# The experts' first bias: broadcast rows added by VectorE in place of a one-hot product

## The chip, the cores and the metric

One NeuronCore of a Trainium2 chip runs the whole program. The metric is the device time of one execution in microseconds (us), lower is better.

## The reference, cut to what matters

One block of a transformer over x of 4 x 512 tokens, 512 wide, all in float32: a modulated layer norm and attention with 16 heads, then a second modulated layer norm and a mixture of experts. The change lies in the routed experts, of which there are 16; each token goes to the two with the highest affinity.

```python
def _experts_all(x, g, gb, w1, b1, w2, b2):
    y = jax.nn.gelu(jnp.einsum('bsd,edf->bsef', x, g) + gb, approximate=False)
    y = y * (jnp.einsum('bsd,edf->bsef', x, w1) + b1)
    return jnp.einsum('bsef,efd->bsed', y, w2) + b2
aff = jax.nn.sigmoid(jnp.einsum('bsd,de->bse', x, wa))
topk_p, topk_i = jax.lax.top_k(aff, K)
topk_p = topk_p / jnp.sum(topk_p, axis=-1, keepdims=True)
...
return x + shared + routed
```

Here d is 512, f is 256, e is 16 and K is 2. The first bias of an expert is gb (256 numbers, for the gate half) and b1 (256, for the up half); b2 is the second bias.

## The kernel before

The program runs attention first, then the function `stage_ffn`, all engines side by side with semaphores between them. In `stage_ffn` the shared experts and the router are worked out for three of the four batches; then the tokens, sorted by expert, are written to the DRAM table `xs_d`, padded so that each expert owns whole blocks of 128 rows. There are 47 such blocks (`NBLK`). The block loop runs over them in order; unneeded ones at the end are worked like the others, as blocks of the last expert. After it come the shared experts of the last batch and the combination of the results.

Each engine has its own copy of the block loop, the function `step`, driven by `blocks` (line 1439: four blocks written out, a hardware loop over groups of four, and the rest written out). The order of instructions within `step` is the order on that engine. In block k:

- TensorE (line 2137) transposes the next block's x (`trans`, line 2100), then multiplies block k's x with the first weights (`gated`: 12 products at lines 2116 to 2118, each 128 x 128 by 512 columns, gate half and up half side by side, since the numbers are split into a high and a low part). Product 13, line 2124, multiplies the one-hot table `oh` of the block's expert with the table `bs[:, 0]` of all experts' first biases. Then `out` works the previous block's second weights (six products at lines 2132 to 2134, and one with `bs[:, 1]` for the second bias, line 2135), and then the transposition of the activated values waits for VectorE (semaphore `em`, line 2148).
- ScalarE: the high part of the next x (line 1699), `one_hot` (line 1695), the gelu of the gate half from PSUM into `y2` (line 1722, waits for `fo`, which line 2124 raises), the high part of the transposed result (line 1726).
- VectorE: the low part of the next x (line 1893), the product of the up half and `y2` (line 1917, waits for the gelu, semaphore `eg`), the previous block's result to SBUF (line 1899), a low part (line 1921).
- SP issues DMAs on its own queue: the x of the block four later (`load_x`, line 1489) once the transposition has freed one of four buffers, and the previous block's result (`store`, line 1545) after line 1899, from two buffers. Each moves 256 KB.
- POOL loads expert weights into rings of three (`expert`, lines 1602 to 1613). For expert e it waits until all blocks of the experts up to e - 3 are done (`lead[e - 2]`, semaphore `oo`), issues the first weights (2 MB, line 1606) and the second (1 MB, line 1608) on its queue, and waits for both to land before it turns to expert e + 1. The experts 0 to 2 are loaded by SP ahead of the loop, so there are 13 such loads.

Ahead of the loop the tables `bs` are filled once: SP loads each bias twice into `braw` (lines 1511 to 1514), VectorE clears `bs` (line 1889), ScalarE copies the high part (lines 1703, 1704) and VectorE makes the low part (line 1905).

Of the kernel before, what the change touches and what calls it, by code (L numbers as in the profile page):

```python
# [6 lines left out]
ALU = mybir.AluOpType  # L7
# [12 lines left out]
P = 128  # L20
# [33 lines left out]
class Kernel:  # L54


    def __init__(self, nc, ctx, ins, out):
        self.nc, self.ctx, self.out = nc, ctx, out
        self.ins = ins
        self.sems = []  # L60
        d = lambda name, shape, dt: nc.dram_tensor(name, shape, dt, kind="Internal").ap()
        self.mod_d = d("mod_d", [B, VECS * D], F32)
        self.wqk_d = d("wqk_d", [H, P, 2, DC, P], F32)
        self.hT_d = d("hT_d", [B, P, DC, 2, S], F32)
        self.cT_d = d("cT_d", [B, P, 2, S], F32)
        self.kpe_d = d("kpe_d", [B, P, 2, S], F32)
        self.c_d = d("c_d", [B, P, TB, 2, P], F32)
        self.qpe_d = d("qpe_d", [B, H * HALF // P, P, P // HALF, S], F32)
        self.mhl_d = d("mhl_d", [H // 2, P, 2, 2, D], F32)
        self.w1s_d = d("w1s_d", [NE, P, DC, 2, 2 * F], F32)  # L70
        self.w2s_d = d("w2s_d", [NE, P, FC, 2, D], F32)
        self.base_d = d("base_d", [B, TB, P, D], F32)
        self.sum_d = d("sum_d", [B, TB, P, D], F32)
        self.h2_d = d("h2_d", [B * S, D], F32)
        self.xs_d = d("xs_d", [NBLK * PB, D], F32)
        self.y_d = d("y_d", [NBLK * PB, D], F32)
        self.ident = self.sb("ident", [P, P], F32)
# [1255 lines left out]
def stage_ffn(K, N):  # L1333
# [10 lines left out]
    with ExitStack() as ctx:  # L1344
# [16 lines left out]
        with ExitStack() as own:  # L1361
            xT = sb("s_xT", [P, 2, 2, DC, PB], F32R, own)
            eT = sb("s_eT", [P, 2, 2, FC, PB], F32R, own)
            bs = sb("s_bs", [P, 2, 2 * F], F32R, own)
        at = sb("s_at", [P, NA, D], F32)
        bst = lt[0:2 * SH, 0:F]
        bT = sb("s_bT", [P, FC, 2 * SH], F32)
# [16 lines left out]
        bt = N.acc  # L1384
        small = N.rows[:, 0, 0:NS]
        trif = N.rows[:, 1, 0:P]
        braw = N.rows[0:48, 2:4]
        xg = N.rows
        free = N.t[:, :, :].rearrange("p t n -> p (t n)")
        wide = lambda n: free[:, n * NT * E:(n + 1) * NT * E].rearrange("p (t e) -> p t e", e=E)  # L1390
# [36 lines left out]
        x_in, tr, x_hi, x_lo = many("x_in", XS), sem("tr"), sem("x_hi"), sem("x_lo")  # L1427
        bs_zero, bs_hi, bs_ok, oh_ok = sem("bs_zero"), sem("bs_hi"), sem("bs_ok"), sem("oh_ok")
        fo, eg, em, et, e_hi, e_lo = sem("fo"), sem("eg"), sem("em"), sem("et"), sem("e_hi"), sem("e_lo")
        step_e, step_p = sem("step_e"), sem("step_p")  # L1430
        oo, yo_ok, y_out = sem("oo"), sem("yo_ok"), many("y_out", 2)
        r_in, s_in, g4_in = many("r_in", NT), many("s_in", LAST - 1), sem("g4_in")
        a_ok, cch, o_ok, o_out = sem("a_ok"), sem("cch"), sem("o_ok"), many("o_out", NA)
# [29 lines left out]
        with nc.Block() as block:  # L1463

            @block.sync
            def _(sp):
# [17 lines left out]
                def keep(b):  # L1484
                    sp.wait_ge(base_ok, b * TB + TB)
                    sp.dma_start(K.sum_d[b].rearrange("t p n -> p t n"), bt[:, :, :]).then_inc(bt_out, 16)

                def load_x(k, u):
                    sp.dma_start(xg[:, u], K.xs_d[bass.ds(k * PB, PB), :]).then_inc(x_in[u], 16)

# [18 lines left out]
                sp.dma_start(row[:, 0:1], K.ins["c_row"]).then_inc(c_in, 16)  # L1509
                sp.dma_start(trif, K.ins["c_const"][2]).then_inc(c_in, 16)  # L1510
                for p in (0, 32):
                    for n, (name, o) in enumerate((("rgb", 0), ("rb1", F))):
                        sp.dma_start(braw[p:p + E, 0, o:o + F], K.ins["L0_ffn_" + name]).then_inc(br_in, 16)
                    sp.dma_start(braw[p:p + E, 1], K.ins["L0_ffn_rb2"]).then_inc(br_in, 16)
                keep(0)
                gbs(1)
                sp.wait_ge(bt_out, 16)
# [13 lines left out]
                sp.wait_ge(tab_ok, 1)  # L1531
                load_x(0, 0)
                load_x(1, 1)
                sp.wait_ge(bs_ok, 1)
                load_x(2, 2)
                load_x(3, 3)
# [2 lines left out]
                sp.wait_ge(sh_o, LAST * TB)  # L1539
                for e in (1, 2):  # L1540
                    weights(None, ring2[:, e], e, None, pre2_in[e])

                def store(k, v):
                    sp.wait_ge(yo_ok, k + 1)
# [2 lines left out]
                def step(j, u):  # L1547
                    k = j * XS + u
                    if left(j, u, XS):
                        sp.wait_ge(tr, k + 1)  # L1550
                        load_x(k + XS, u)
                    if past(j, u, 1):
                        store(k - 1, (u + 1) % 2)

                blocks(sp, step)

# [78 lines left out]
            def _(act):  # L1635
# [61 lines left out]
                def x_high(k, u):  # L1697
# [1 line left out]
                    nc.scalar.activation(xT[:, u % 2, 0], px[:, :].rearrange("p (c n) -> p c n", c=DC), ACT.Copy).then_inc(x_hi, 1)  # L1699

                act.wait_ge(bs_zero, 1)
                act.wait_ge(br_in, 96)
                nc.scalar.activation(bs[0:E], braw[0:E], ACT.Copy)
                nc.scalar.activation(eT[32:32 + E].rearrange("p u s f n -> p (u s f n)"), braw[32:32 + E].rearrange("p a n -> p (a n)"),
                                     ACT.Copy).then_inc(bs_hi, 1)
                act.wait_ge(tab_ok, 1)
                one_hot(0, 0)
                one_hot(1, 1)
# [2 lines left out]
                def step(j, u):  # L1711
                    k = j * XS + u
                    if left(j, u, 1):
                        if past(j, u, 1):
                            act.wait_ge(fo, k)
                        x_high(k + 1, u + 1)
                    if past(j, u, 2):
                        act.wait_ge(oo, k - 1)
                    if left(j, u, 2):
                        one_hot(k + 2, (u + 2) % XS)  # L1720
                    act.wait_ge(fo, k + 1)
                    nc.scalar.activation(y2[:, u % 2], pg[:, u % 2, 0, 0:F], ACT.Gelu).then_inc(eg, 1)
                    act.wait_ge(et, k + 1)
                    if not past(j, u, 1):
                        act.wait_ge(bs_ok, 1)
                    nc.scalar.activation(eT[:, u % 2, 0], py.rearrange("p (f n) -> p f n", f=FC), ACT.Copy).then_inc(e_hi, 1)
# [20 lines left out]
            def _(dve):  # L1747
# [138 lines left out]
                    y_low(2, m)  # L1886
                for b in range(B):
                    dve.wait_ge(xs_out[b], 16 * TB * TOP)
                v.memset(bs[:, :, :].bitcast(U32), 0).then_inc(bs_zero, 1)

                def x_low(k, u):
                    dve.wait_ge(x_hi, k + 1)
# [8 lines left out]
                for t in range(TB):  # L1901
                    update(2, t)
                    if t == 0:
                        dve.wait_ge(bs_hi, 1)
                        tt_(bs[32:32 + E].rearrange("p a n -> p (a n)"), braw[32:32 + E].rearrange("p a n -> p (a n)"),
                            eT[32:32 + E].rearrange("p u s f n -> p (u s f n)").bitcast(F32), ALU.subtract).then_inc(bs_ok, 1)
                    if t == 2:
                        x_low(0, 0)
                for u in range(2):
# [2 lines left out]
                def step(j, u):  # L1912
                    k = j * XS + u
                    if left(j, u, 1):
                        x_low(k + 1, u + 1)
                    dve.wait_ge(eg, k + 1)
                    tt_(y2[:, u % 2], pg[:, u % 2, 0, F:2 * F], y2[:, u % 2], ALU.mult).then_inc(em, 1)
                    if past(j, u, 1):
                        rows(k - 1, (j * 2 + (u - 1) // 2) * 16 + 16, u + 1)
                    dve.wait_ge(e_hi, k + 1)  # L1920
                    tt_(eT[:, u % 2, 1], py.rearrange("p (f n) -> p f n", f=FC), eT[:, u % 2, 0].bitcast(F32),
                        ALU.subtract).then_inc(e_lo, 1)
# [35 lines left out]
            def _(pe):  # L1958
# [150 lines left out]
                def gated(k, u, e, s):  # L2109

                    ahead = None
                    pe.wait_ge(landed1, e)
                    pe.wait_ge(x_lo, k + 1)
                    w = lambda c, i: ring1[:, bass.ds(s, 1), c, i].rearrange("p a n -> p (a n)")
                    for c in range(DC):
                        nc.tensor.matmul(pg[:, u % 2, 0], xT[:, u % 2, 0, c], w(c, 0), start=c == 0, stop=False)  # L2116
                        nc.tensor.matmul(pg[:, u % 2, 0], xT[:, u % 2, 0, c], w(c, 1), start=False, stop=False)  # L2117
                        nc.tensor.matmul(pg[:, u % 2, 0], xT[:, u % 2, 1, c], w(c, 0), start=False, stop=False)  # L2118
                        if c == 1 and k + 1 < NBLK:
                            ahead = expert(k + 1)  # L2120
                        elif c == 2 and k + 1 < NBLK:
                            ahead = (ahead, place(k + 1))
                    pe.wait_ge(oh_ok, k + 1)
                    nc.tensor.matmul(pg[:, u % 2, 0], oh[:, u], bs[:, 0], start=False, stop=True).then_inc(fo, 1)
                    return ahead

                def out(k, u, e, s):
                    pe.wait_ge(landed2, e)
                    pe.wait_ge(e_lo, k + 1)
                    w = lambda f, i: ring2[:, bass.ds(s, 1), f, i].rearrange("p a n -> p (a n)")  # L2130
                    for f in range(FC):
                        nc.tensor.matmul(po[:, u % 2], eT[:, u % 2, 0, f], w(f, 0), start=f == 0, stop=False)  # L2132
                        nc.tensor.matmul(po[:, u % 2], eT[:, u % 2, 0, f], w(f, 1), start=False, stop=False)
                        nc.tensor.matmul(po[:, u % 2], eT[:, u % 2, 1, f], w(f, 0), start=False, stop=False)  # L2134
                    nc.tensor.matmul(po[:, u % 2], oh[:, u], bs[:, 1], start=False, stop=True).then_inc(oo, 1)

                def step(k, e, s, old):
                    j, u = k // XS, k % XS
# [90 lines left out]
```

## Time and profile before

| | |
|---|---|
| time, median of 3 runs | 1440.58 us (1440.45 to 1441.32) |
| the profiled execution's own time | 1440.44 us |
| its span, first to last instruction | 1438.7 us |
| mean granted TensorE clock | 0.981 |
| TensorE busy | 1354.2 us, 94% of the span |
| VectorE busy | 830.1 us, 58% |
| ScalarE busy | 671.7 us, 47% |
| POOL busy | 388.8 us, 27% |

The shares are means over all stages. The block loop lies between about 1124 and 1381 us of the span. A matmul is listed with its whole time in the pipeline, while the next one starts earlier, so the distance between two starts is what one costs. PEld is TensorE's weight load, which overlaps. SPq and POOLq are the sequencers of SP and POOL, which issue DMAs. In brackets behind a row stands how long the engine was idle before it and what ended that.

### The profile page before, as it was taken

How to read it: one execution, taken by the hardware profiler on the slowest of the kernel's cores; microseconds unless marked ns; L12 is line 12 of the kernel's file. 1: busy time of each engine (PE TensorE's matmuls, PEld its weight loads, DVE VectorE, ACT ScalarE, POOL GpSimd, SP SyncE). 2: the span in 40 equal slices, each digit the busy share in tenths (PEclk: the TensorE clock that was granted, in tenths of full speed). 3: DMA queues.
4: the chain of work that ended last, by engine and by line, in shares of the span. 5: the costliest groups of instructions: out<-in, count | busy, mean ns of one | idle time of the engine just before them, and what ended most of it. 6: DMA issues, size and time to landing. Idle time of an engine off the chain costs nothing. (4 is left out here: it accounts for less than half of the span.)

```text
span 1438.7 us, 23329 instructions
## 1 busy us (share of the span) xinstructions
PE 1354.2 (94%) x7060; PEld 1138.9 (79%) x7060; DVE 830.1 (58%) x1710; ACT 671.7 (47%) x1551; POOL 388.8 (27%) x309
## 2 busy tenths in 40 slices
PE   6899987999999999999999999996999899998993
PEld 3666776888888888888888888885887787887872
DVE  5787754655666666566766666654464444443448
ACT  3333426666666566666667666661322232332322
POOL 0343562100003091030740204604735000000035
PEclk9999999999999999999999999997999999999997
DMA  9999867998887668686799766855459588888357
GB/s 291 381 378 342 321 249 252 354 319 306 296 317 265 223 225 310 218 307 202 275 368 358 236 205 225 294 204 198 180 180 355 193 330 300 328 303 313 120 168 271
DMA packets 172842, 394.21 MB, mean 274 GB/s; under 512 B 23848, under 2 KB 81260, under 8 KB 160736
## 3 DMA queue, kind: packets, MB, share of 16 engines
q1 hardware_dynamic: 155520, 297.04, 59.8%
q0 software_dynamic: 17248, 96.22, 17.8%
q8 instruction: 42, 0.69, 0.2%
q14 instruction: 32, 0.26, 0.1%
HBM read 245.84 MB, written 146.83 MB: 273 GB/s over the span
## 5 line engine op out<-in xcount | busy, mean ns | idle before, releaser
L1112 ACT ACTIVATE a_pr<-a_pr,a_stat 128x128 f32<-128x128 f32 (+3 forms) x256 | 142.0, 555 | 114.2 <-DVE a_stat L1185 113.8
L1282 PEld LDWEIGHTS a_psY<-a_pT,a_cv 128*128 128x128 f32 x768 | 124.0, 189 | 15.6 <-issue 2.1
L1282 PE MATMUL a_psY<-a_pT,a_cv 128*128 128x256 f32 (+2 forms) x768 | 134.5, 324 | 1.9 <-DVE a_pT L1204 1.9
L1185 DVE CUSTOM_DVE_ANT_0 a_pr<-a_psS,f_mask 128x128 f32<-128x128 f32 (+3 forms) x256 | 114.7, 486 | 30.0 <-PE a_psS L1270 29.2
L1118 ACT ACTIVATE a_pr<-a_pr,a_stat 128x128 f32<-128x128 f32 (+3 forms) x256 | 122.3, 550 | 0.0
L1128 ACT ACTIVATE a_oT<-a_psY 128x512 fp32r<-128x512 f32 x64 | 38.2, 597 | 154.5 <-PE a_psY L1282 154.5
L102 PE MATMUL a_psX<-a_hT,a_wqk 128*128 128x512 f32 (+1 forms) x256 | 101.4, 396 | 7.7 <-issue 3.9
L1215 DVE TENSOR_TENSOR n_acc<-a_psZ,n_acc 128x512 f32<-128x512 f32 x125 | 86.4, 691 | 36.3 <-PE a_psZ L104 34.7
L1199 DVE TENSOR_TENSOR a_oT<-a_psY,a_oT 128x512 fp32r<-128x512 f32 x64 | 44.2, 691 | 108.0 <-ACT a_oT L1128 108.0
L103 PE MATMUL a_psX<-a_hT,a_wqk 128*128 128x512 f32 (+1 forms) x256 | 101.1, 395 | 0.0
L104 PE MATMUL a_psX<-a_hT,a_wqk 128*128 128x512 f32 (+1 forms) x256 | 100.8, 394 | 0.0
L102 PE MATMUL a_psZ<-a_mh,a_oT 128*128 128x512 f32 x250 | 98.6, 394 | 0.8 <-issue 0.8
L103 PE MATMUL a_psZ<-a_mh,a_oT 128*128 128x512 f32 x250 | 98.5, 394 | 0.0
L104 PE MATMUL a_psZ<-a_mh,a_oT 128*128 128x512 f32 x250 | 98.4, 394 | 0.0
L1194 DVE SCALAR_TENSOR_TENSOR a_qT<-a_psX,a_qT 128x512 fp32r<-128x512 f32 x64 | 44.3, 692 | 88.2 <-ACT a_qT L1122 88.2
L1208 DVE TENSOR_TENSOR a_ws<-a_rw,a_ws 128x768 fp32r<-128x768 f32 x72 | 75.4, 1047 | 27.4 <-ACT a_ws L1138 27.0
L1266 PE MATMUL a_psS<-a_cT,a_qT 128*128 (+3 forms) x256 | 88.1, 344 | 1.7 <-DVE a_qT L1194 1.7
L2116 PE MATMUL s_pg<-s_ring,s_xT 128*128 x188 | 79.2, 421 | 5.6 <-POOLq L1611 5.6
L1204 DVE TENSOR_TENSOR a_pT<-a_psT,a_pT 128x512 fp32r<-128x512 f32 x128 | 81.9, 681 | 2.2 <-ACT a_pT L1133 2.2
L1267 PE MATMUL a_psS<-a_cT,a_qT 128*128 (+3 forms) x256 | 82.8, 323 | 0.0
L1270 PE MATMUL a_psS<-a_kpe,a_qpe 128*128 (+3 forms) x256 | 82.7, 323 | 0.0
L1268 PE MATMUL a_psS<-a_cT,a_qT 128*128 (+3 forms) x256 | 82.7, 323 | 0.0
(317 smaller groups left out, 3429.9 us busy)
## 6 DMA issues: line engine op xcount, KB each, us to landing
w1s_d<-a_ws SPq DMA_DIRECT2D x72, 512.0 KB, 3.5
a_wqk<-wqk_d SPq DMA_DIRECT2D x64, 512.0 KB, 5.2
a_mh<-mhl_d SPq DMA_DIRECT2D x32, 1024.0 KB, 5.3
s_ring<-w1s_d POOLq DMA_DIRECT2D x13, 2048.0 KB, 9.1
w2s_d<-a_ws SPq DMA_DIRECT2D x72, 256.0 KB, 4.0
qpe_d<-p_qs SPq DMA_DIRECT2D x16, 1024.0 KB, 5.1
a_rw<-in_L_ffn_rw SPq DMA_DIRECT2D x128, 128.0 KB, 3.6
a_qpe<-qpe_d SPq DMA_DIRECT2D x64, 256.0 KB, 3.3
```

The costliest lines, as they stand in the source:

```text
L102: nc.tensor.matmul(out, sh, mh, start=n == 0, stop=False)
L103: nc.tensor.matmul(out, sh, ml, start=False, stop=False)
L104: last = nc.tensor.matmul(out, sl, mh, start=False, stop=n == len(pairs) - 1)
L1112: nc.scalar.activation(pr[i], pr[i], ACT.Exp, bias=nmax[:, i:i + 1], scale=-1.0, accum_out=rsum[:, i:i + 1]).then_inc(ex, 1)
L1118: nc.scalar.activation(pr[i], pr[i], ACT.Copy, scale=rinv[:, i:i + 1]).then_inc(nr, 1)
L1185: nc.vector.tensor_tensor_reduce(out=pr[i], in0=score[i][:, 0:w], in1=mask[:, S - w:S], scale=-1.0, scalar=3e38, op0=ALU.add, op1=ALU.min, ...
L1215: nc.vector.tensor_tensor(acc[:, t], src, acc[:, t], ALU.add).then_inc(ac, 1)
L1266: nc.tensor.matmul(out, qT[:, 0, q], k_(cT, 0), start=True, stop=False)
L1267: nc.tensor.matmul(out, qT[:, 0, q], k_(cT, 1), start=False, stop=False)
L1268: nc.tensor.matmul(out, qT[:, 1, q], k_(cT, 0), start=False, stop=False)
L1270: nc.tensor.matmul(out, qpe[:, u, q], k_(kpe, 1), start=False, stop=True).then_inc(sc, 1)
L1282: m = nc.tensor.matmul(psY[:, q0:S], cv[:, j, cs], pT[:, ps, o:o + w], start=n == 0, stop=n == 11)
```

## The change

The two first biases are copied side by side into a new DRAM table `b1_d` (16 rows of 512). For each block, SP reads the block's expert and loads its row of `b1_d` into all 128 partitions of one of two buffers (256 KB a block): one buffer is new, the other is `gbr`. The load of block k + 2 is issued after the two adds of block k and after the store of block k - 1. VectorE adds the gate half of the products and the bias into `y2`, then the up half and its bias in place in PSUM; the gelu takes `y2` and writes it; then come the product and the rest as before. The product at line 2124 is gone, and `fo` is raised by the last product with x. The table `bs` keeps only the second bias, and the wait for `oh_ok` moves to the product at line 2135.

```diff
@@ -72,6 +72,7 @@
         self.h2_d = d("h2_d", [B * S, D], F32)
+        self.b1_d = d("b1_d", [E, 2 * F], F32)
         self.xs_d = d("xs_d", [NBLK * PB, D], F32)
@@ -1361,7 +1362,8 @@
             eT = sb("s_eT", [P, 2, 2, FC, PB], F32R, own)
-            bs = sb("s_bs", [P, 2, 2 * F], F32R, own)
+            bs = sb("s_bs", [P, D], F32R, own)
+            own_b = sb("s_b1", [P, 2 * F], F32, own)
         at = sb("s_at", [P, NA, D], F32)
@@ -1384,7 +1386,8 @@
         trif = N.rows[:, 1, 0:P]
-        braw = N.rows[0:48, 2:4]
+        braw = N.rows[0:48, 2]
+        b1 = [own_b[:, :], gbr[:, :]]
         xg = N.rows
@@ -1427,7 +1430,8 @@
         fo, eg, em, et, e_hi, e_lo = sem("fo"), sem("eg"), sem("em"), sem("et"), sem("e_hi"), sem("e_lo")
-        step_e, step_p = sem("step_e"), sem("step_p")
+        step_e, step_p, step_b = sem("step_e"), sem("step_p"), sem("step_b")
+        b1_out, b1_in, bg_ok, bu_ok = sem("b1_out"), many("b1_in", 2), sem("bg_ok"), sem("bu_ok")
         oo, yo_ok, y_out = sem("oo"), sem("yo_ok"), many("y_out", 2)
@@ -1484,6 +1488,10 @@
                     sp.dma_start(K.sum_d[b].rearrange("t p n -> p t n"), bt[:, :, :]).then_inc(bt_out, 16)
+
+                def load_b(k, v):
+                    e = sp.value_load(be1[0:1, bass.ds(k, 1)], min_val=1, max_val=E)
+                    sp.dma_start(b1[v], K.b1_d[bass.ds(e - 1, 1)].broadcast_to([P, 2 * F])).then_inc(b1_in[v], 16)

@@ -1509,9 +1517,9 @@
                 for p in (0, 32):
-                    for n, (name, o) in enumerate((("rgb", 0), ("rb1", F))):
-                        sp.dma_start(braw[p:p + E, 0, o:o + F], K.ins["L0_ffn_" + name]).then_inc(br_in, 16)
-                    sp.dma_start(braw[p:p + E, 1], K.ins["L0_ffn_rb2"]).then_inc(br_in, 16)
+                    sp.dma_start(braw[p:p + E], K.ins["L0_ffn_rb2"]).then_inc(br_in, 16)
+                for name, o in (("rgb", 0), ("rb1", F)):
+                    sp.dma_start(K.b1_d[:, o:o + F], K.ins["L0_ffn_" + name]).then_inc(b1_out, 16)
                 keep(0)
@@ -1531,6 +1539,9 @@
                 load_x(1, 1)
+                sp.wait_ge(b1_out, 32)
+                sp.sem_inc(step_b, 1)
+                load_b(0, 0)
                 sp.wait_ge(bs_ok, 1)
@@ -1539,6 +1550,8 @@
                     weights(None, ring2[:, e], e, None, pre2_in[e])
+                sp.wait_ge(base_ok, LAST * TB)
+                load_b(1, 1)

@@ -1551,6 +1564,10 @@
                         store(k - 1, (u + 1) % 2)
+                    if left(j, u, 2):
+                        sp.wait_ge(bu_ok, k + 1)
+                        sp.sem_inc(step_b, 1)
+                        load_b(k + 2, u % 2)

@@ -1699,10 +1716,9 @@
                 act.wait_ge(bs_zero, 1)
-                act.wait_ge(br_in, 96)
+                act.wait_ge(br_in, 32)
                 nc.scalar.activation(bs[0:E], braw[0:E], ACT.Copy)
-                nc.scalar.activation(eT[32:32 + E].rearrange("p u s f n -> p (u s f n)"), braw[32:32 + E].rearrange("p a n -> p (a n)"),
-                                     ACT.Copy).then_inc(bs_hi, 1)
+                nc.scalar.activation(eT[32:32 + E, 0].rearrange("p s f n -> p (s f n)"), braw[32:32 + E], ACT.Copy).then_inc(bs_hi, 1)
                 act.wait_ge(tab_ok, 1)
@@ -1718,8 +1734,8 @@
                         one_hot(k + 2, (u + 2) % XS)
-                    act.wait_ge(fo, k + 1)
-                    nc.scalar.activation(y2[:, u % 2], pg[:, u % 2, 0, 0:F], ACT.Gelu).then_inc(eg, 1)
+                    act.wait_ge(bg_ok, k + 1)
+                    nc.scalar.activation(y2[:, u % 2], y2[:, u % 2], ACT.Gelu).then_inc(eg, 1)
                     act.wait_ge(et, k + 1)
@@ -1886,7 +1902,7 @@
                     dve.wait_ge(xs_out[b], 16 * TB * TOP)
-                v.memset(bs[:, :, :].bitcast(U32), 0).then_inc(bs_zero, 1)
+                v.memset(bs[:, :].bitcast(U32), 0).then_inc(bs_zero, 1)

@@ -1902,8 +1918,8 @@
                         dve.wait_ge(bs_hi, 1)
-                        tt_(bs[32:32 + E].rearrange("p a n -> p (a n)"), braw[32:32 + E].rearrange("p a n -> p (a n)"),
-                            eT[32:32 + E].rearrange("p u s f n -> p (u s f n)").bitcast(F32), ALU.subtract).then_inc(bs_ok, 1)
+                        tt_(bs[32:32 + E], braw[32:32 + E], eT[32:32 + E, 0].rearrange("p s f n -> p (s f n)").bitcast(F32),
+                            ALU.subtract).then_inc(bs_ok, 1)
                     if t == 2:
@@ -1913,6 +1929,12 @@
                         x_low(k + 1, u + 1)
+                    dve.wait_ge(fo, k + 1)
+                    dve.wait_ge(b1_in[u % 2], j * 32 + (u // 2) * 16 + 16)
+                    half = lambda o: pg[:, u % 2, 0, o:o + F]
+                    tt_(y2[:, u % 2], half(0), b1[u % 2][:, 0:F], ALU.add).then_inc(bg_ok, 1)
+                    tt_(half(F), half(F), b1[u % 2][:, F:2 * F], ALU.add).then_inc(bu_ok, 1)
+                    dve.wait_ge(bu_ok, k + 1)
                     dve.wait_ge(eg, k + 1)
@@ -2115,13 +2137,12 @@
                         nc.tensor.matmul(pg[:, u % 2, 0], xT[:, u % 2, 0, c], w(c, 1), start=False, stop=False)
-                        nc.tensor.matmul(pg[:, u % 2, 0], xT[:, u % 2, 1, c], w(c, 0), start=False, stop=False)
+                        m = nc.tensor.matmul(pg[:, u % 2, 0], xT[:, u % 2, 1, c], w(c, 0), start=False, stop=c == DC - 1)
                         if c == 1 and k + 1 < NBLK:
...
                             ahead = (ahead, place(k + 1))
-                    pe.wait_ge(oh_ok, k + 1)
-                    nc.tensor.matmul(pg[:, u % 2, 0], oh[:, u], bs[:, 0], start=False, stop=True).then_inc(fo, 1)
+                    m.then_inc(fo, 1)
                     return ahead
@@ -2132,7 +2153,8 @@
                         nc.tensor.matmul(po[:, u % 2], eT[:, u % 2, 1, f], w(f, 0), start=False, stop=False)
-                    nc.tensor.matmul(po[:, u % 2], oh[:, u], bs[:, 1], start=False, stop=True).then_inc(oo, 1)
+                    pe.wait_ge(oh_ok, k + 1)
+                    nc.tensor.matmul(po[:, u % 2], oh[:, u], bs[:, :], start=False, stop=True).then_inc(oo, 1)

```

## Rows read from the trace of the kernel before

**Rows 1.** Chain in order of time, 1140 to 1318: start, us, what.

```profile
1146.94 12.73 DMA s_ring<-w2s_d
...
1162.08 12.43 DMA s_ring<-w2s_d
...
1306.94 8.92 DMA s_ring<-w1s_d
```

**Rows 2.** Timeline, issues of the first two weight loads: start, us, engine, line.

```profile
1145.58 0.60 PE L2100 MATMUL s_px<-ident,n_rows 128*128 128x128 f32 x4
...
1146.35 0.59 POOL L1606 DMA_DIRECT2D s_ring<-w1s_d  x1 [40.59 <-PE s_po L2135]
...
1161.49 0.53 POOL L1606 DMA_DIRECT2D s_ring<-w1s_d  x1 [13.97 <-PE s_po L2135]
```

**Rows 3.** Line 1606: count, ns of one, first and last start.

```profile
L1606 POOL DMA_DIRECT2D s_ring<-w1s_d x13: 530/530/592, 1146.4 to 1321.3; - x13
```

**Rows 4.** Waits, TensorE, 1146 to 1380: us, times, longest.

```profile
PE s_pg L2116 <- POOLq L1611: 5.6, 3, 2.9
```

**Rows 5.** Timeline of one block.

```profile
1156.01 0.60 PE L2100 MATMUL s_px<-ident,n_rows 128*128 128x128 f32 x4
...
1156.95 0.36 SPq L1545 DMA_DIRECT2D y_d<-n_t  x1
...
1158.97 0.39 PE L2118 MATMUL s_pg<-s_ring,s_xT 128*128 x1
...
1159.20 0.39 PE L2124 MATMUL s_pg<-s_bs,s_oh 128*128 128x512 f32 x1
...
1159.63 0.38 ACT L1722 ACTIVATE n_t<-s_pg 128x256 f32<-128x256 f32 x1 [2.19 <-PE s_pg L2124]
...
1160.04 0.42 DVE L1917 TENSOR_TENSOR n_t<-s_pg,n_t 128x256 f32<-128x256 f32 x1 [2.08 <-ACT n_t L1722]
...
1160.79 0.37 PEld L2148 LDWEIGHTS s_pl<-ident,n_t 128*128 128x128 f32 x2
...
1161.24 0.60 PE L2100 MATMUL s_px<-ident,n_rows 128*128 128x128 f32 x4
```

**Rows 6.** Timeline of block 0, VectorE and TensorE.

```profile
1129.14 0.42 DVE L1917 TENSOR_TENSOR n_t<-s_pg,n_t 128x256 f32<-128x256 f32 x1 [3.67 <-ACT n_t L1722]
...
1129.62 0.44 PE L2148 MATMUL s_pl<-ident,n_t 128*128 128x128 f32 x2 [0.93 <-DVE n_t L1917]
```

**Rows 7.** Line 1538, four rows of 2 KB broadcast.

```profile
DMA to landing us min/median/max: 4.5/4.9/5.3
```

**Rows 8.** Timeline of SP's issues beside two weight loads.

```profile
1146.27 0.34 SPq L1545 DMA_DIRECT2D y_d<-n_t  x1
1146.99 0.35 SPq L1489 DMA_DIRECT2D n_rows<-xs_d  x1
...
1162.08 0.35 SPq L1545 DMA_DIRECT2D y_d<-n_t  x1
1162.64 0.34 SPq L1489 DMA_DIRECT2D n_rows<-xs_d  x1
```

**Rows 9.** By line, issue to landing of those four, in order.

```profile
DMA to landing us min/median/max: 2.0/2.0/2.0
...
DMA to landing us min/median/max: 9.6/9.6/9.6
...
DMA to landing us min/median/max: 10.3/10.3/10.3
...
DMA to landing us min/median/max: 12.2/12.2/12.2
```

**Rows 10.** Windows: us, busy by engine, PE clock, DMA share, GB/s.

```profile
1146.40:1321.30 174.90, 169.28 (x831) 140.19 (x830) 67.78 (x128) 49.52 (x128) 12.82 (x25) 0.99 0.84 313
1302.00:1304.00 2.00, 2.00 (x6) 1.56 (x7) 0.00 (x0) 0.00 (x0) 0.00 (x0) 0.54 0.98 370
1304.00:1306.00 2.00, 2.00 (x7) 1.58 (x6) 0.00 (x0) 0.00 (x0) 0.00 (x0) 0.60 0.63 240
```

## Prediction

> **What bounds the kernel now.** I read the page's chain of waits first: its costliest line is one kind of transfer, the routed experts' second weights. The chain in order of time shows where: from 1146.9 us on it is load after load, each issued when the last has landed, with POOL's own 1.8 us between (1146.94 + 12.73 = 1159.67; the next issue is at 1161.49 [rows 2]), until the first weights of the last load but one, 8.92 after 1306.94, let TensorE go on at 1315.9 [rows 1]. There are 13 such loads [rows 3]. Yet in the same stretch TensorE waits for weights only 3 times, 5.6 us in all [rows 4]: the load chain and TensorE run nearly level, and after 1316 TensorE alone sets the end of the stage. So what is saved on TensorE before 1316 buys little, and what is put on the DMA queues or on the chain inside a block can cost.
>
> One block, in order of time [rows 5]: TensorE starts the transpositions at T = 1156.01; the last product with x starts at T+2.96, the one-hot product at T+3.19, 0.23 later; the gelu starts 0.43 after that, VectorE's product with the up half 0.41 later, and takes 0.42. TensorE meanwhile does the previous block's seven products and loads the next transposition's weights at T+4.78; the next block starts at 1161.24, so a block is 5.23 us. VectorE's product ends at 1160.46, so it has 0.33 us in hand. That is all the cover there is.
>
> **TensorE's part.** 47 products go, each 0.23 us of issue [rows 5] though listed at 0.39. The fill of the biases, at one time, becomes half as wide, four instructions before block 0: the block waits for x and weights there, so nothing.
>
> **The chain inside a block.** New order: last product, VectorE adds to the gate half, ScalarE gelu, VectorE multiplies. The add has the operands and shape of L1917 (128x256, PSUM and SBUF to SBUF): 0.42 [rows 5]. The gelu now reads SBUF; I keep 0.38. The second add (up half, in PSUM in place) runs under the gelu: 0.42 + 0.42 against 0.42 + 0.03 + 0.38, level; its write to PSUM isn't in the trace, bounds 0.3 to 0.6 from the same row, so up to 0.2 more. Sum from the start of the last product: 0.43 + 0.42 + 0.03 + 0.38 + 0.03 + 0.42 = 1.71, plus 0.06 from VectorE's end to TensorE (block 0, where nothing covers it: 1129.14 + 0.42 to 1129.62 [rows 6]) = 1.77. TensorE would be ready after seven products, 7 x 0.227 = 1.59. It waits 0.2. Per block: -0.23 + 0.20 = -0.03, bounds -0.1 to +0.2; 47 blocks: -1.4 us, between -5 and +9. The product's gain is thus gone before any DMA is counted: a free block stays at 5.20. VectorE has room: 67.8 us busy in 174.9 [rows 10], 2.0 per 5.2, now 0.84 more.
>
> **The new transfers.** Per block one load of 256 KB (128 rows of 2 KB) on SP's queue, in order behind the store of y (issued at T+0.94 of the next block [rows 5]) and ahead of the next x. A row broadcast in this way lands in 4.5 to 5.3 us with four in a row [rows 7]. SP has to read the expert first (x follows the store by 0.56 [rows 8]; with the read I put the load at 1.1 after it): for block k+2 it is issued at T+2.0 of block k+1. It is needed when block k+2's products end, 5.20 + 2.96 + 0.43 = 8.6 after the same T. So it may take 6.6 us. Two buffers give no more.
>
> Now the trace: SP's queue is all but stopped while expert weights are on the way. The store issued at 1146.27, just before the load at 1146.35 [rows 2], lands in 2.0; the x at 1146.99 takes 9.6; with a load issued at 1161.49, the store at 1162.08 takes 10.3 and the x at 1162.64 takes 12.2, landing at 1174.84, 0.33 after the weights' 1162.08 + 12.43 [rows 1, 8, 9]. So during a load one transfer of SP's gets through, about 10.2 to 10.9 after the load's issue; the second lands 13.35 after it, the rest behind, by 256 KB at 370 GB/s [rows 10] 0.7 apart. Neither x (four buffers) nor y (two) hurts today. The bias has 6.6 us, and can't have them under a load.
>
> In the Trainium skill, "DMA: Bandwidth & Descriptors", Queues, rings and completion order, each DMA engine takes turns between the queue rows that have work, a packet at a time. If turns gave half the bandwidth each, SP would get some 185 GB/s of the 370 that a full stretch moves, a store and a bias would take 2.8 us, and the bias would be in time: that is the condition of the first two rivals. The trace's 10.3 and 12.2 us speak against it.
>
> **What a load costs.** A load is released by the end of a block; when POOL is waiting it issues 0.77 after T (1145.58 to 1146.35 [rows 2]). The bias of the block after next is issued 1.2 later, too late. TensorE does one block, runs through the next until its transposition, and waits for the adds of that block. From bias landed to next T is 0.05 + (5.20 - 3.39) = 1.86.
> - The bias second in the queue: lands T+0.77+13.35 = T+14.12, next T at 15.98 for two blocks, 5.6 over 10.4. First in the queue: T+0.77+10.9, next T at 13.53, 3.1 over.
> - Which of the two hangs on the store, issued at T+0.94, 0.17 after the load: one issued 0.08 before a load passed, one 0.59 after didn't [rows 2, 8, 9]. Open; both ends are kept.
> - Where the next load may follow at once (its release lies two blocks on), POOL issues 1.82 after the landing. High end: 0.37 before the next T, so the new block's bias is late again: 4.4 over. Low end: 2.1 after the next T, so the bias gets by; 0.65 over four times, 3.9 twice where three such loads follow each other.
> - TensorE then stands still for over 3 us. After its longest wait for weights, 2.9 us [rows 4], over just before 1302, the granted clock was 0.54 and 0.60 in the next 4 us, the 1.2 GHz level for most of it [rows 10]: 0.92 + 0.80 = 1.7 us lost. Where another wait follows at once this is hidden in it; else it is paid: 7 times.
>
> The routing of these inputs, worked out from the reference, gives the 16 experts 3 2 3 2 3 2 2 3 3 3 3 2 2 2 3 and 9 blocks (7 of them empty). A load of expert e is released when experts up to e-3 are done, so releases lie at blocks 3, 5, 8, 10, 13, 15, 17, 20, 23, 26, 29, 31, 33: 7 loads (experts 3, 5, 7, 10 to 13) are of the first kind, 6 of the second. The 5.6 + 1.7 us of today's waits for weights and their slow clock vanish, since loads no longer lag.
> - High: 7 x 5.6 + 6 x 4.4 + 7 x 1.7 - 7.3 = 39.2 + 26.4 + 11.9 - 7.3 = +70.
> - Low: 7 x (3.1 + 1.7) + 4 x 0.65 + 2 x 3.9 - 7.3 = 33.6 + 2.6 + 7.8 - 7.3 = +37.
> The critical question is even, so I take the middle, +54, with -1 of the free blocks: +53 on the profiled execution's 1440.4, which lies within 0.2 of the median 1440.6. **Forecast 1493.5 us.** The rest (start of the stage, the two copies of bias tables inside DRAM, the tail) I take at nothing: they lie under TensorE's work well ahead of block 0, and without that cover two more 256 KB on SP's queue cost 0.7 each.
>
> **Rivals.**
> - *The weights pay instead.* SP's queue gets its share, the biases come in time, and the weight loads, which set the chain, get later. Up to the last load 35 biases, 9.2 MB, need 25 us at the 370 GB/s of a full stretch (share 0.98); the mean DMA share from 1146 to 1321 is 0.84, so 28 us of 175 are idle, but mostly in the 1.8 us pauses and the start-up of each load [rows 10]. Between 0 and 25, I say +16: 1456. For it: an added packet must be served at someone's cost. Against: 10 us landings beside weights that keep to 12.7 and 12.4 [rows 1].
> - *Not slower.* The biases come in time and their bytes fit into the idle share; only the -0.03 per block remains, -1.4, bounds -5 to +0: 1439. It needs every bias to land within 6.6 us of its issue. For it: outside loads a 256 KB transfer lands in 2.0 us [rows 9]. Against: 13 loads of 13 us cover nearly all blocks from 4 to 36.
> - *Locked worse.* The bias is third in the queue (behind a late x too), 0.7 later on all 13 loads, which is 9 us, and y's two buffers make VectorE wait for stores of 10.3 us, for which I add as much again: 1440 + 70 + 9 + 9 = 1528.
>
> **Chances.** Forecast mechanism 0.72, its own range 1472 to 1512; weights pay 0.12; not slower 0.09; worse 0.07. Under 0.2% (2.9 us) a measurement of this kernel can't be told from no change. The not-slower rival splits into faster 0.05 and same 0.04; a hundredth of the weights rival is same. Faster 0.05, same 0.05, slower 0.90. The range takes in the forecast's two ends and the weights rival's middle: 1455 to 1518.
>
> **What would show it.** Right: TensorE waits at the transposition of y (L2148 of before) released by VectorE, 13 waits of 3 to 7 us behind bias landings of 10 to 13.5 us; VectorE's add waiting for a DMA and not for TensorE; no wait for weights any more; granted clock well under 0.98 between 1146 and the end; blocks outside loads at 5.2 us; pauses between weight loads well over 1.8 us. Wrong: bias landings of 5 us, weights landing later than 12.5 (second rival), or blocks at 5.0 us (the chain inside a block is shorter than 1.77). If TensorE's waits are few and short, the idea of a stopped SP queue falls.

## The result, and the profile after

The changed kernel takes 1496.5 us (median of 8 runs, 1492.9 to 1502.6), the kernel before 1441.1 in the same comparison (8 runs, 1440.2 to 1442.2): a ratio of 1.0389, 95% interval 1.0371 to 1.0408, 55 us slower. The profiled execution's span is 1495.8 us against 1438.7, 57 us more.

First the waits of the changed kernel between 1146 and 1380 us (who waited, for whom, us in all, times, longest). Line 1935 is the add to the gate half, 1939 VectorE's product, 2170 the transposition behind it (1917 and 2148 of before).

```profile
DVE n_t L1935 <- DMA s_gb<-b_d: 43.6, 8, 7.1
DVE n_t L1935 <- DMA s_b<-b_d: 23.0, 5, 6.9
...
PE s_pl L2170 <- DVE n_t L1939: 46.9, 12, 5.6
```

VectorE's add waits for a bias 13 times, once for each weight load, 66.6 us; TensorE stands still for it 12 times, 46.9 us. The waits for weights of [rows 4] are gone.

One of them in order of time (start us, us, engine, line, operation):

```profile
1178.77 0.53 POOL L1623 DMA_DIRECT2D s_ring<-w1s_d  x1 [15.34 <-PE s_po L2157]
...
1179.06 0.35 SPq L1558 DMA_DIRECT2D y_d<-n_t  x1
...
1179.35 0.53 POOL L1625 DMA_DIRECT2D s_ring<-w2s_d  x1
...
1180.37 0.56 SPq L1494 DMA_DIRECT2D s_b<-b_d  x1
...
1192.27 0.42 DVE L1935 TENSOR_TENSOR n_t<-s_pg,s_b 128x256 f32<-128x256 f32 x1 [6.86 <-DMA s_b<-b_d]
...
1192.73 0.42 ACT L1738 ACTIVATE n_t<-n_t 128x256 f32<-128x256 f32 x1 [7.85 <-DVE n_t L1935]
1193.25 0.42 DVE L1939 TENSOR_TENSOR n_t<-s_pg,n_t 128x256 f32<-128x256 f32 x1 [0.21 <-ACT n_t L1738]
...
1193.73 0.69 PE L2170 MATMUL s_pl<-ident,n_t 128*128 128x128 f32 x2 [5.34 <-DVE n_t L1939]
```

The first weights are issued at 1178.77, the store 0.3 later, the bias 1.6 later. Issue to landing of the first weights and of the second (POOL's two issues at 1178.77 and 1179.35), of that store, of that bias, and of the bias of block 40, when no weights are on the way:

```profile
DMA to landing us min/median/max: 9.2/9.2/9.2
...
DMA to landing us min/median/max: 12.7/12.7/12.7
...
DMA to landing us min/median/max: 9.1/9.1/9.1
...
DMA to landing us min/median/max: 11.9/11.9/11.9
...
DMA to landing us min/median/max: 3.4/3.4/3.4
```

The store lands at 1188.2, 0.2 after the first weights; the bias lands at 1192.25, 0.2 after the second weights and 13.5 after the first weights' issue, second in SP's queue, as the x of [rows 8, 9]. The add starts at once. So it is at ten of the 13 loads: the bias that the add waits for lands 0.2 to 0.3 us after the second weights. The windows over the block loop, over the slow clock at the end of this wait, and over the stretch behind another wait, of 2.9 us (us, busy by engine, clock, DMA share, GB/s):

```profile
1130.00:1437.00 307.00, 258.58 (x1149) 203.19 (x1150) 136.36 (x277) 72.77 (x182) 13.82 (x26) 0.92 0.69 248
1192.40:1199.20 6.80, 5.47 (x16) 4.61 (x17) 2.77 (x6) 1.59 (x4) 1.05 (x2) 0.50 0.65 230
1326.00:1332.00 6.00, 4.61 (x23) 3.86 (x24) 3.60 (x8) 2.01 (x5) 0.00 (x0) 1.00 0.73 271
```

At the end of the first of these waits and behind it the granted clock is 0.50, the 1.2 GHz level; behind the other it stays at 1.00. There are nine such slow stretches in the loop, at the eight waits of TensorE of 3.9 us and more and at one of 1.9, and none at those of 1.0, 1.7 and 2.9. Together they last 51.3 us, and TensorE works in 41.6 of them, so they cost it 20.8 us; in the rest it stands still anyway. The loop before has one, which costs 1.7 [rows 10].

Last, a block with no load beside it:

```profile
1397.59 0.39 PE L2140 MATMUL s_pg<-s_ring,s_xT 128*128 x1
...
1398.02 0.43 DVE L1935 TENSOR_TENSOR n_t<-s_pg,s_gb 128x256 f32<-128x256 f32 x1 [1.47 <-PE s_pg L2140]
...
1398.36 0.42 DVE L1936 TENSOR_TENSOR s_pg<-s_pg,s_gb 128x256 f32<-128x256 f32 x1
...
1398.48 0.42 ACT L1738 ACTIVATE n_t<-n_t 128x256 f32<-128x256 f32 x1 [2.46 <-DVE n_t L1935]
...
1398.99 0.42 DVE L1939 TENSOR_TENSOR n_t<-s_pg,n_t 128x256 f32<-128x256 f32 x1 [0.22 <-ACT n_t L1738]
...
1399.47 0.20 PEld L2170 LDWEIGHTS s_pl<-ident,n_t 128*128 128x128 f32 x2 [0.33 <-DVE n_t L1939]
1399.48 0.44 PE L2170 MATMUL s_pl<-ident,n_t 128*128 128x128 f32 x2
...
1399.75 0.49 PE L2122 MATMUL s_px<-ident,n_rows 128*128 128x128 f32 x3
```

From the last product with x to the transposition's weight load it is 1.88 us (forecast 1.77); TensorE waits 0.33 for it. But the transposition then follows its weight load in 0.01 and the next block 0.28 after that load, where before the load ran 0.23 ahead of it (1160.79 and 1161.02) and the next block came 0.45 after the load [rows 5]. So a free block is 5.12 to 5.15 us, not 5.20.

### The profile page after: what moved, and what is told of

It reads as the page before. It is cut to its first block and busy times, and to the rows that moved or that the text cites. A ratio compares the mean times of both kernels' runs of the same rounds, so it can differ in the third digit from the quotient of the medians.

```text
span 1495.8 us, 23768 instructions
## 1 busy us (share of the span) xinstructions
PE 1370.6 (92%) x7013; PEld 1140.8 (76%) x7013; DVE 868.1 (58%) x1804; ACT 671.9 (45%) x1551; POOL 388.3 (26%) x309
## 5 line engine op out<-in xcount | busy, mean ns | idle before, releaser
L1738 ACT ACTIVATE n_t<-n_t 128x256 f32<-128x256 f32 x47 | 19.6, 417 | 178.5 <-DVE n_t L1935 178.5
L1267 PE MATMUL a_psS<-a_cT,a_qT 128*128 (+3 forms) x256 | 88.1, 344 | 1.7 <-DVE a_qT L1195 1.7
L2138 PE MATMUL s_pg<-s_ring,s_xT 128*128 x188 | 85.0, 452 | 0.0
L1268 PE MATMUL a_psS<-a_cT,a_qT 128*128 (+3 forms) x256 | 82.8, 323 | 0.0
```

Source lines behind the costliest of these rows:

```text
L1267: nc.tensor.matmul(out, qT[:, 0, q], k_(cT, 0), start=True, stop=False)
L1268: nc.tensor.matmul(out, qT[:, 0, q], k_(cT, 1), start=False, stop=False)
```

## The experiments

All medians are of 4 to 10 runs, each beside the kernel before on the same chip; the part of the program ahead of the block loop differs by up to 9 us from one profiled execution to another, so what happens inside the loop is read there, from the activated values' transposition in block 0 to that in block 46: 248.2 us before, 304.9 after.

**No loads in the loop.**

```diff
-                    if left(j, u, 2):
-                        sp.wait_ge(bu_ok, k + 1)
-                        sp.sem_inc(step_b, 1)
-                        load_b(k + 2, u % 2)
...
-                    dve.wait_ge(b1_in[u % 2], j * 32 + (u // 2) * 16 + 16)
+                    dve.wait_ge(b1_in[u % 2], 16)
```

> The changed kernel, but the bias is loaded only for blocks 0 and 1 and stays in the two buffers (so later blocks add another expert's bias); both adds stay. Theory (the late bias loads cost it all): all the slowdown goes. A free block of the changed kernel is 5.15 us against 5.22, but up to block 35 the expert weights set the pace, so only some 15 blocks give 0.07 each: 1440 us (1438 to 1442), waits for weights back at 5 us or more, no wait of VectorE's add for a DMA. Rival (the two adds and the longer chain inside a block cost a good part): well above 1445 us.

Measured: 1442.4 us (runs from 1434.4 to 1446.2), ratio 1.0005 (0.9988 to 1.0022), just above the expected range. Inside the loop it takes 247.1 us, 1.1 less than before. TensorE's waits:

```profile
PE s_pg L2134 <- POOLq L1624: 7.0, 3, 2.6
PE s_pl L2166 <- DVE n_t L1935: 1.5, 1, 1.5
```

The whole slowdown lies with the loads; the adds and the longer chain cost nothing here. What blocks of 5.12 to 5.15 save is largely given back at the three waits for weights, 7.0 us against the 5.6 of [rows 4], and at the slow clock, two stretches in place of one.

**Loads that nobody reads.** Each block's bias goes to one of four idle buffers, waited for four blocks later.

```diff
+        idle = [gbr[:, :], ys[:, 0], ys[:, 1], N.t[:, 2]]
...
-                        load_b(k + 2, u % 2)
+                        load_b(k + 2, 1 + u)
...
+                    if past(j, u, 4):
+                        dve.wait_ge(b1_in[1 + u], j * 16)
```

> As the changed kernel, but each block's bias goes to one of four buffers that nobody reads and that are waited for four blocks later; all blocks add the first expert's bias. The bytes and issues stay, the short deadline goes. Theory: SP's queue now has to carry 8.4 transfers of 256 KB per weight load at full pace and passes about one under a load and six in the pause, so something is left: 1448 us (1441 to 1456). Rival (the weights pay for the added bytes): weight loads land later than 13.2 us after their issue, 1456 us or more. If the whole of the 56 us stays, the deadline wasn't the cause.

Measured: 1446.5 us, ratio 1.0040 (1.0026 to 1.0054). Same bytes, and the same issues but for one: some 50 of the 55 us are gone.

**Four buffers.**

```diff
-        b1 = [own_b[:, :], gbr[:, :]]
+        b1 = [own_b[:, :], gbr[:, :], ys[:, 0], ys[:, 1]]
...
-                    if left(j, u, 2):
+                    if left(j, u, XS):
...
-                        load_b(k + 2, u % 2)
+                        load_b(k + XS, u)
...
-                    dve.wait_ge(b1_in[u % 2], j * 32 + (u // 2) * 16 + 16)
+                    dve.wait_ge(b1_in[u], j * 16 + 16)
```

> The changed kernel with four bias buffers in place of two: the load for block k+4 is issued in block k's turn, so it may take some 17 us instead of 6.6. Right biases for all blocks. Theory: no load takes over 13 us, the waits of VectorE for biases go, time as with unread loads, 1448 us (1439 to 1456). Rival (bytes): the same place or worse, with later weights. Rival (adds and chain cost): 1470 or more.

Measured: 1446.5 us, ratio 1.0028 (1.0007 to 1.0048). A bias still takes up to 12.2 us to land, and no add waits for one. Issue to landing of all the biases:

```profile
DMA to landing us min/median/max: 3.2/6.9/12.2
```

The waits of TensorE for weights and of VectorE for stores, between 1120 and 1390 us:

```profile
PE s_pg L2139 <- POOLq L1629: 7.5, 3, 3.8
...
DVE n_t L1916 <- DMA y_d<-n_t: 6.4, 8, 1.7
```

So the deadline of 6.6 us is the cause. The bytes themselves cost 3 to 5 us: with the unread loads the waits for weights are 9.5 us, and in both runs the two slow stretches are longer and cost TensorE 5.4 and 6.0 us, against 3.3 without loads.

**The bias ahead of the store.** One order turned round in SP's turn.

```diff
-                    if past(j, u, 1):
-                        store(k - 1, (u + 1) % 2)
                     if left(j, u, 2):
                         sp.wait_ge(bu_ok, k + 1)
                         sp.sem_inc(step_b, 1)
                         load_b(k + 2, u % 2)
+                    if past(j, u, 1):
+                        store(k - 1, (u + 1) % 2)
```

> The changed kernel with one order turned round on SP: within a block's turn the bias of block k+2 is issued right after the adds of block k, ahead of the wait for and the store of block k-1. Issued some 2 us earlier, just before a weight load starts rather than just after it, it gets by; the next one stands third behind store and x, lands about 14.0 us after the load's issue and is needed at 13.3. Theory (place in SP's queue against the load's issue decides): waits of about 1 to 3 us per load in place of 5.1, 1458 us (1445 to 1472). Rival (any bias load beside weights is too slow wherever it stands): 1490 or more.

Measured: 1458.3 us, ratio 1.0124 (1.0103 to 1.0145). The adds' waits fall from 66.6 to 34.1 us, TensorE's from 46.9 to 18.4:

```profile
DVE n_t L1935 <- DMA s_b<-b_d: 23.1, 6, 4.7
PE s_pl L2170 <- DVE n_t L1939: 18.4, 10, 3.0
DVE n_t L1935 <- DMA s_gb<-b_d: 11.0, 4, 3.0
```

Nothing but an issue some 2 us earlier, and two thirds of the loss are gone. At the first load the bias issued 0.9 us before the weights lands in 3.6; the next one, issued at 1152.51, lands 0.2 after the second weights, and the add waits for that one 4.4 us. The earlier issue also leaves each bias 2 us more; the run doesn't separate that from the place in the queue.

**The bias on ScalarE's queue.**

```diff
+                    if left(j, u, 2):
+                        act.wait_ge(bu_ok, k + 1)
+                        act.sem_inc(step_b, 1)
+                        e_ = act.value_load(be1[0:1, bass.ds(k + 2, 1)], min_val=1, max_val=E)
+                        act.dma_start(b1[u % 2], K.b1_d[bass.ds(e_ - 1, 1)].broadcast_to([P, 2 * F])).then_inc(b1_in[u % 2], 16)
```

> The changed kernel with the per-block bias loads issued by ScalarE on its own queue, after the high part of the transposed result, so that they no longer stand behind SP's stores and x. If each queue gets turns of its own beside the weights, 256 KB land in 5 to 8 us and nearly all waits go: 1446 us (1440 to 1456). If everything beside the weights shares the same small part, the first in a queue still lands 10 to 11 us after the load's issue, waits of some 3 us per load stay: 1477 us (1465 to 1490). The order among SP's transfers alone as the cause is excluded if this stays above 1485.

Measured: 1471.3 us, ratio 1.0220 (1.0196 to 1.0244), between the two. The start of a load, in order of time:

```profile
1149.52 0.34 SPq L1558 DMA_DIRECT2D y_d<-n_t  x1
1149.59 0.59 POOL L1619 DMA_DIRECT2D s_ring<-w1s_d  x1 [40.46 <-PE s_po L2158]
1149.91 0.34 ACTq L1743 DMA_DIRECT2D s_gb<-b_d  x1
```

Issue to landing of that bias, then of the second weights of all 13 loads:

```profile
DMA to landing us min/median/max: 10.9/10.9/10.9
...
DMA to landing us min/median/max: 12.3/13.4/14.6
```

Alone in its queue, with no store ahead of it, 256 KB still take 10.9 us beside the weights. So it isn't SP's order alone: the first transfer of either queue lands about when the first weights do. The second weights land in 13.4 us in place of 12.6, but that isn't the second queue's doing alone: with the bias ahead of the store, all on SP's queue, they took 13.5. TensorE's waits fall from 46.9 to 24.9 us, the longest from 5.6 to 3.5; the 2 us or so between being second and first compare with 2.5 between the two ends of the forecast.

**Half the bytes.** Rows of 1 KB, the gate half only, from block 2 on.

```diff
-                        load_b(k + 2, u % 2)
+                        load_b(k + 2, u % 2, F)
```

> The changed kernel with per-block loads of the gate half only, 128 rows of 1 KB (from block 2 on the up half keeps an old bias). Half the bytes, as many rows. Theory (a transfer that stands second in SP's queue waits for the end of the weights whatever its size): landings under a load stay at 11 to 13.5 us, 1490 us (1478 to 1498). Rival (bytes decide): half of the slowdown goes, 1468.

Measured: 1494.5 us, ratio 1.0374 (1.0353 to 1.0394); the bias issued at 1180.8 lands after 11.9 us, as with 2 KB rows, and again 0.2 after the second weights. The bytes of the bias don't matter. It has as many rows as before, 128; a bias of fewer rows was not run.

**The product alone.** The kernel before with neither the product nor anything in its place.

```diff
-                    pe.wait_ge(oh_ok, k + 1)
-                    nc.tensor.matmul(pg[:, u % 2, 0], oh[:, u], bs[:, 0], start=False, stop=True).then_inc(fo, 1)
+                    m.then_inc(fo, 1)
```

> The kernel before without the one-hot product of the first bias, nothing in its place (so the first bias is missing). What the removed product is worth alone. Block 0.227 us shorter, 5.0 us, where nothing else holds: blocks 0 to 3 and from 35 on, 15 x 0.227 = 3.4 us; in between the weight loads set the pace and the gain turns into waits for weights (5.6 us before, to 12 us): 1437 us (1436 to 1438.5). Rival (TensorE sets the pace everywhere): 47 x 0.227 = 10.7, 1430 us.

Measured: 1438.6 us, ratio 0.9990 (0.9977 to 1.0003). Blocks are 4.98 to 5.00 us, 0.23 shorter, and inside the loop 0.6 us are left of 46 x 0.227 = 10.4:

```profile
PE s_pg L2116 <- POOLq L1611: 14.2, 4, 4.0
```

The waits for weights grow from 5.6 to 14.2 us, 8.6 more, and a second stretch at the slow clock takes 1.5.

**The weights sooner.** In the kernel before, POOL issues the next expert's first weights once the last one's first weights have landed and the release has come, the second weights likewise. The core of the edit:

```diff
-                    pool.wait_ge(rw1_in[s], i * 16)
-                    pool.sem_inc(landed1, 1)
-                    pool.wait_ge(rw2_in[s], i * 16)
-                    pool.sem_inc(landed2, 1)
+                    pool.wait_ge(rw1_in[s], i * 16)
+                    pool.sem_inc(landed1, 1)
+                    issue(e + 1, n, 0)
+                    pool.wait_ge(rw2_in[s], i * 16)
+                    pool.sem_inc(landed2, 1)
+                    issue(e + 1, n, 1)
```

> The kernel before, with POOL issuing the next expert's first weights as soon as the last expert's first weights have landed (and its release has come), not after the second ones: the pause of 1.8 us between two loads goes. Tests that the load chain, not TensorE, sets the pace up to block 35. Theory: the three waits for weights (5.6 us) and the slow clock behind them go, 1433 us (1431 to 1438). Rival (the pauses are what lets SP's x and stores through): waits for x or y take their place, no gain or slower, 1440 to 1455.

Measured: 1432.0 us, ratio 0.9946 (0.9927 to 0.9966): faster than both kernels, by 8 us over the one before. All of TensorE's waits from 1120 to 1380 us:

```profile
PE s_px L2113 <- issue: 2.7, 1, 2.7
PE s_px L2113 <- DMA n_rows<-xs_d: 1.2, 1, 1.2
PE s_po L2145 <- DVE s_eT L1934: 1.2, 1, 1.2
PE s_pl L2161 <- DVE n_t L1930: 0.9, 1, 0.9
```

None for weights, and all four lie ahead of block 2. Inside the loop it is 239.6 us, 8.5 less than before. Three kernels with this edit say what the parts are worth once the weights are out of the way.

**The product alone, with the weights sooner.** Both edits above in one kernel.

```diff
+                    issue(e + 1, n, 0)
...
-                    nc.tensor.matmul(pg[:, u % 2, 0], oh[:, u], bs[:, 0], start=False, stop=True).then_inc(fo, 1)
+                    m.then_inc(fo, 1)
```

> The kernel before without the one-hot product (first bias missing) and with the earlier issue of the next first weights. Theory (the weights' chain, not TensorE, swallowed the 10.7 us that the product costs): with that chain out of the way the product's 47 x 0.227 = 10.7 us show, 1432 - 10 = 1422 us (1419 to 1426). Rival (something else holds the blocks at 5.2): 1429 or more.

Measured: 1420.8 us, ratio 0.9863 (0.9840 to 0.9886), 11 us under the one with the product. Inside the loop it is 230.7 us, 8.9 less: of 46 x 0.227 = 10.4 us all but 1.5 show, and those are lost at two blocks of 5.8 and 5.7 us.

**The adds without loads, with the weights sooner.** The changed kernel, each buffer loaded once.

```diff
+                    issue(e + 1, n, 0)
...
+                    dve.wait_ge(b1_in[u % 2], 16)
+                    half = lambda o: pg[:, u % 2, 0, o:o + F]
+                    tt_(y2[:, u % 2], half(0), b1[u % 2][:, 0:F], ALU.add).then_inc(bg_ok, 1)
+                    tt_(half(F), half(F), b1[u % 2][:, F:2 * F], ALU.add).then_inc(bu_ok, 1)
```

> The changed kernel with biases loaded for blocks 0 and 1 only (later blocks add another expert's bias) and the earlier issue of the next first weights: what the change could bring at best, with neither its loads nor the weights in the way. The product's 0.227 us less what the longer chain inside a block takes back, 5.12 to 5.15 against 5.22: 47 x 0.08 = 4, 1428 us (1425 to 1431).

Measured: 1430.6 us, ratio 0.9921 (0.9899 to 0.9943). Inside the loop it is 236.7 us, 2.9 less than with the product and no adds (4 were forecast by the blocks of 5.12 to 5.15): the adds take back all but that. The medians are only 1.4 us apart, as the part ahead of the loop was longer here.

**Four buffers, with the weights sooner.**

```diff
+                    issue(e + 1, n, 0)
...
+                    if left(j, u, XS):
+                        sp.wait_ge(bu_ok, k + 1)
+                        sp.sem_inc(step_b, 1)
+                        load_b(k + XS, u)
...
+                    dve.wait_ge(b1_in[u], j * 16 + 16)
```

> The four bias buffers together with POOL's earlier issue of the next first weights. Right biases. The weights no longer hold TensorE, so a block's 5.15 us in place of 5.22 could count in all 47: 1432 - 3 = 1429 us. Against it: per 14.5 us SP and POOL then move 3.1 + 2.8 x 0.79 = 5.3 MB, 370 GB/s, all that a full stretch moved, and no pause is left for SP. I expect the bytes to take more than the 3 us: 1436 us (1428 to 1446). If 1429, the bytes cost nothing when the deadline is long.

Measured: 1440.1 us, ratio 0.9988 (0.9968 to 1.0007). From 1147 to 1321 us the DMA engines are full (window row, columns as above):

```profile
1147.00:1321.00 174.00, 167.87 (x804) 130.61 (x802) 91.78 (x192) 51.06 (x128) 13.83 (x26) 1.00 0.97 366
```

TensorE stands still 6 of these 174 us, 3.1 of them waiting for x; and VectorE waits for stores to leave their two buffers:

```profile
DVE n_t L1929 <- DMA y_d<-n_t: 38.2, 21, 4.7
```

So the rival of the bytes is real at full load: 9.5 us against the adds without loads (10.3 inside the loop), 8 against neither adds nor loads. In the changed kernel it stood behind the deadline.

## Why the prediction was right, and where its steps missed

- *What bounds the stage* (the load chain level with TensorE up to block 35): shown by the product alone, which gains 0.6 us inside the loop, and by the same edit with sooner weights, which gains 8.9.
- *The product's gain is eaten inside the block*: shown in kind. The step was off in size on both sides. The chain is 1.88, not 1.77 (gelu 0.42 from SBUF, not 0.38, and 0.09, not 0.03, from it to the product); but the wait hides the head start of the transposition's weight load, which the sum had not counted. Blocks are 0.07 to 0.10 shorter, not 0.03: 3 to 5 us in place of 1.4.
- *Two buffers give 6.6 us, a load takes them away*: shown, by unread loads and by four buffers, each of which removes some 50 of the 55 us.
- *Cost per load.* The question left open, first or second in the queue, fell to second for ten of the 13 loads, as at 1178.77, where the store, issued 0.3 after the weights, took 9.1. The high end for the waits would have been 39.2 + 26.4 = 66 us, the low end some 32, the middle 49; TensorE's measured waits are 46.9. One reason lies in that trace: where a load's issue fell just behind a bias, as at the second load, the bias got by in 5 us, which the high end allowed for nowhere. Not 13 waits of 3 to 7 us came, as was forecast, but 12, four of them under 3. The total came out at the middle, but not because the middle was argued: that was a choice between two ends, and luck.
- *The slow clock*: mis-sized. Forecast 7 x 1.7 = 12 us, less 1.7 of before; measured 20.8, less 1.7. There were nine stretches, not seven, and each cost 2.3 us, not 1.7. Idle time and time lost to the clock while TensorE works are different time, so they add up: the run with the adds, no bias loads and sooner weights, without these waits or a slow stretch behind block 0, takes 236.7 us inside the loop, and 236.7 + 46.9 + 20.8 = 304.4 against 304.9.
- *The sum*: the misses partly cancel. The clock was 9 us too low, the blocks' gain 2 to 3 too small, TensorE's waits 2 too high; 3 us are left between forecast and median.
- *The rivals*: "the weights pay" was wrong as the main cause: the second weights land in 12.6 us (median of 13), before in 12.5. Its bytes cost 3 to 5 us by themselves. "Not slower" is what the kernel does with its loads taken away (1442.4). "Locked worse" did not come: no wait of VectorE for a store is left among the larger ones.

In the Trainium skill, "DMA: Bandwidth & Descriptors", Queues, rings and completion order, engines take turns between queue rows by packets. The trace agrees: the turns are even, but in packets, not in bytes. Packets, MB and share of each queue (q0 has POOL's weights, q1 SP's transfers, q10 ScalarE's), in the changed kernel from 1182 to 1187 us, then in the run with the bias on ScalarE's queue from 1152 to 1159:

```profile
q0 software_dynamic: 138, 1.82, 85.0%
q1 hardware_dynamic: 140, 0.26, 13.4%
...
q0 software_dynamic: 113, 1.83, 65.2%
q10 hardware_dynamic: 114, 0.23, 12.5%
q1 hardware_dynamic: 110, 0.23, 9.2%
```

SP gets as many packets as POOL, 1.9 KB each against 13 KB. That is where the prediction's reading failed: it took a turn to be half the bandwidth, 185 GB/s, and held the 10.3 and 12.2 us against turns altogether. From 1146 to 1380 us the changed kernel's 26 weight transfers are 3744 packets and SP's 98 are 14014, some 144 a transfer whether it moves 2 MB or 256 KB. So one SP transfer goes through with the first weights and one with the second, which is when they land; and half the bytes in as many rows change nothing. No run with fewer, longer rows tested this.

## What to carry to other kernels

A small transfer with a short deadline must be judged by its landing time beside the largest transfer that can be on the way, not by its own size: 3.4 us alone, 12 us here, and halving its bytes in as many rows changed nothing. What went through beside the weights was counted in packets, not bytes. Either issue it so early that the longest such stretch fits (four buffers), or don't replace compute by it. Before an instruction is taken off the busiest engine, ask what arrives at its next wait: here the same product was worth 0.6 us or 8.9 us inside the loop, as the weights' chain stood in the way or not.

## What the runs showed that was not expected

- Where TensorE waits just before this transposition, part of the wait is free: the transposition's weight load otherwise runs 0.23 us ahead of its matmul (block at 1156.01 before), and after a wait the matmul follows it in 0.01 (at 1399.47 after).
- VectorE's add that writes PSUM in place takes 0.42 us, like the one that writes SBUF; the gelu of 128 x 256 takes 0.42 from SBUF and 0.38 from PSUM.
- The 1.8 us pause between POOL's loads, in which SP's late transfers land in the kernel before, could go without harm: from 1147 to 1321 us the DMA share was 0.88 and TensorE never stood still. With 256 KB more per block it reached 0.97, and VectorE waited 38 us for stores.
